# Attention and expert layer in one kernel: the third and fourth flips moved around the output projection

**Profiler page.** The page is one execution under the profiler, slowest core; times in us unless marked ns, Lnnn a source line. Parts: engine busy times, 40 slices in busy tenths (PEclk is TensorE's granted clock), DMA queues, the critical chain, the costliest instruction groups (busy, mean ns, idle before and its releaser), DMA issues.

```text
span 1058.6 us, 19590 instructions
## 1 busy us (share of the span) xinstructions
PE 1010.7 (95%) x6990; PEld 929.4 (88%) x6990; DVE 751.6 (71%) x2115; ACT 663.5 (63%) x1415; POOL 400.3 (38%) x484
## 2 busy tenths in 40 slices
PE   7999999999999999999999899998999999999995
PEld 5789878888878898888888799997999999999985
DVE  5887866787767787667878654437745778878895
ACT  6877667777767777677777542334334566566683
POOL 4555454455453544545454400000370132232232
PEclk9999999999999999999999999999999999999998
DMA  9500000000000000000002116664574132232221
GB/s 296 134 1 16 2 15 17 16 1 16 15 2 16 15 17 1 16 16 8 9 11 71 46 31 225 227 228 161 182 264 86 41 57 45 41 57 45 36 46 20
DMA packets 51376, 67.44 MB, mean 64 GB/s; under 512 B 9168, under 2 KB 47056, under 8 KB 50128
## 3 DMA queue, kind: packets, MB, share of 16 engines
q1 hardware_dynamic: 44128, 56.74, 16.8%
q0 software_dynamic: 7152, 9.46, 5.6%
HBM read 42.79 MB, written 23.40 MB: 63 GB/s over the span
## 4 chain that ended last, share of the span: by engine, by line
PE 70%; issue 10%; DVE 9%; ACT 5%; POOL 4%; DMA 0%; POOLq 0%; DVEq 0%; ACTq 0%
PE scores L1462 6%; PE shared L1462 5%; PE scores L1464 5%; PE scores L1463 5%; PE shared L1464 5%; PE shared L1463 5%; PE flip L1549 5%; PE summed L1462 4%; PE summed L1463 4%; PE summed L1464 4%; PE mixed L1462 4%; PE mixed L1463 3%; PE mixed L1464 3%; PE flip L1464 3%; PE flip L1462 3%
## 5 line engine op out<-in xcount | busy, mean ns | idle before, releaser
L544 POOL TENSOR_TENSOR probs<-probs,rinv 128x256 f32<-128x256 f32 (+3 forms) x252 | 179.2, 742 | 175.3 <-DVE rinv L1010 175.3
L986 DVE CUSTOM_DVE_ANT_0 probs<-scores,mask 128x256 f32<-128x256 f32 (+3 forms) x252 | 119.1, 490 | 73.1 <-issue 73.1
L677 ACT ACTIVATE probs<-probs,nbias,rq 128x256 f32<-128x256 f32 (+3 forms) x252 | 163.9, 652 | 0.2 <-DVE nbias L1003 0.2
L612 POOL DMA_INDIRECT out<-y,meta x39 | 66.0, 1693 | 189.4 <-DVE y L1300 182.0
L904 DVE TENSOR_TENSOR pT_lo<-flip,pT_hi 128x512 fp32r<-128x512 f32 x160 | 103.9, 682 | 20.2 <-ACT pT_hi L683 20.1
L521 POOL TENSOR_TENSOR rq<-ssq,power 128x4 f32<-128x4 f32 x80 | 82.4, 1030 | 93.8 <-DVE ssq L995 93.8
L904 DVE TENSOR_TENSOR ew_lo<-resident,ew_hi 128x1024 fp32r<-128x1024 f32 (+3 forms) x114 | 113.5, 997 | 1.2 <-ACT ew_hi L691 1.0
L683 ACT ACTIVATE pT_hi<-flip 128x512 fp32r<-128x512 f32 x160 | 88.9, 596 | 21.8 <-PE flip L1549 21.4
L691 ACT ACTIVATE ew_hi<-resident 128x1024 fp32r (+6 forms) x114 | 97.7, 872 | 4.7 <-PE shared L1464 2.6
L691 ACT ACTIVATE h_hi<-h 128x512 fp32r<-128x512 f32 (+1 forms) x96 | 53.6, 559 | 69.6 <-DVE h L1037 69.6
L1549 PE MATMUL flip<-ident,probs 128*128 128x128 f32 x636 | 87.8, 276 | 8.8 <-POOL probs L544 4.9
(11 more groups left out here) (248 smaller groups left out, 3357.5 us busy)
## 6 DMA issues: line engine op xcount, KB each, us to landing
resident<-experts SPq DMA_DIRECT2D x9, 1920.0 KB, 8.1
slots_dram<-rows_out SPq DMA_DIRECT2D x2, 2120.0 KB, 19.1
xb<-x2n_dram SPq DMA_DIRECT2D x16, 256.0 KB, 7.1
out<-y SPq DMA_DIRECT2D x16, 256.0 KB, 2.2
xb<-slots_dram SPq DMA_DIRECT2D x16, 256.0 KB, 3.2
x_tok<-x SPq DMA_DIRECT2D x16, 128.0 KB, 2.2
probs<-Wq SPq DMA_DIRECT2D x8, 256.0 KB, 5.4
x_dram<-rows_out SPq DMA_DIRECT2D x16, 128.0 KB, 1.7
```

Source lines behind the costliest of these rows:

```text
L544: pool.tensor_tensor(row, row, scale, ALU.mult).then_inc(s_probs, 1)
L612: pool.indirect_dma_start(out=out, out_offset=bass.IndirectOffsetOnAxis(ap=meta[:, r, EXPERTS:META].bitcast(mybir.dt.int32), axis=0), in_= ...
L677: nc.scalar.activation(row, row, ACT.Exp, bias=nbias[:, u, h:h + 1], scale=rq[:, s % KV, h:h + 1], accum_out=rowsum[:, u, h:h + 1]).then_i ...
L986: nc.vector.tensor_tensor_reduce(out=probs_of(s, h), in0=scores[p % 2][:, 0:n_keys], in1=mask[:, SEQ - n_keys:SEQ], scale=1.0, scalar=-3.0 ...
```

**Starting point.**

| | before |
|---|---|
| time, median of 3 runs | 1060.31 us (1060.19 to 1060.47) |
| time of the profiled execution | 1060.31 us |
| its span | 1058.6 us |
| TensorE matmul busy | 1010.7 us (95%) |
| VectorE busy | 751.6 us (71%) |
| ScalarE busy | 663.5 us (63%) |
| GpSimd busy | 400.3 us (38%) |

**Task.**

```python
def attention(x, Wq, Wk, Wv, Wo, gq, gk):     # 16 heads, 4 key heads, head size 128
    q = rms_norm((x @ Wq).reshape(B, S, 16, 128), gq)
    k = rms_norm((x @ Wk).reshape(B, S, 4, 128), gk)
    v = (x @ Wv).reshape(B, S, 4, 128)
    k, v = repeat(k, 4), repeat(v, 4)
    attn = softmax(where(causal, q @ k.T * 128 ** -0.5, -inf))
    return (attn @ v).reshape(B, S, 2048) @ Wo

x = x + attention(layernorm(x), ...)
x = x + experts(layernorm(x), ...)            # 8 experts of inner size 640, top 2, and 2 shared ones
```

**Modification.** In steps with four key blocks and g below 3, the fourth flip goes behind the output projection and the late fill. In the g = 3 steps with three or four key blocks, the middle fill goes ahead of the third and fourth flips, and the projection stays in front of both. Only TensorE's order is changed; with one or two key blocks it stays as it was.

```diff
                 elif t:
                     project_out(t - 1, g)
-                for j in range(2, keys):
-                    flip_tile(m, j)
                 if g == KV - 1:
                     for f in middle(s):
                         fill(f)
-                elif t:
+                for j in range(2, min(keys, 3)):
+                    flip_tile(m, j)
+                if g < KV - 1 and t:
                     project_out(t - 1, g)
                 for f in late(s):
                     fill(f)
+                for j in range(3, keys):
+                    flip_tile(m, j)
                 for j in range(keys):
                     mix(m, j)
```

**After the run.** The kernel now needs 0.67% less time.

| | before | after |
|---|---|---|
| time, median of 4 runs each | 1060.39 us (1060.19 to 1061.37) | 1052.64 us (1051.89 to 1053.19) |
| span of the profiled execution | 1058.6 us | 1050.5 us |
| TensorE matmul busy | 1010.7 us (95%) | 1006.4 us (96%) |
| VectorE busy | 751.6 us | 751.8 us |
| ScalarE busy | 663.5 us | 663.4 us |

The ratio is 0.9933, 95% interval 0.9919 to 0.9947: 7.7 us faster.

The account below looks back on a forecast made before the run. The prediction took TensorE to bound the attention part, with only its short idle times to win. From 1060.3 us, less 3 and 2, plus 1, it forecast about 1056.3 us, range 1054.0 to 1059.6.

Parts of the forecast that it names:

- The wait for pT_lo in the mixes: Third mix in g = 3 steps: 4.4 us of waits vanish at four blocks, 0.3 us stays at three; about 3 us gained.
- The waits of the flips for their banks: Transposes in g = 3 and g = 0 steps find free banks: 0.2 to 0.3 us in some eight steps, about 2 us.
- The charge of 1 us for ScalarE's later work: Steps with g below 3: fourth flip about 1.6 us later moves back exponentials and next query copy; 1 us lost.
- The rival outcome: Late fourth copy delays exponentials and row maxima in twelve steps, 0.5 us each, 6 us: 1061.5 us; no chance of its own.

**Why the prediction had the direction and cause right and the size too small.**

**The main cause is a mismatch of order between two engines.** In a step TensorE transposes the probabilities in one to four blocks (flips), ScalarE copies out the high part of each, VectorE writes the low part (pT_lo), and TensorE multiplies both with the values (mixes); the query fill is the projection of the next queries, which ScalarE copies out too. In the last step of a tile (g = 3) TensorE issued flips three and four ahead of the query fill, while ScalarE was programmed to copy out the fill first. The flips' high copies began 3.17 us after the flips; behind the fill TensorE had only the first two mixes to fill that time, and idled 0.52 us for the third block's pT_lo. With the fill issued first the copies begin after 0.70 us. In the traces the four-block steps of this kind fell from 13.06 to 11.93 us (three of them) and the three-block ones from 10.00 to 9.55 (four), 5.2 us. With this part of the change alone (the fill ahead of flips three and four, all else as before) the kernel took 1054.31 us beside 1058.72 for the kernel before. That it is the mismatch, and not the later place of the flips, is shown by the kernel with TensorE's old order and ScalarE's copies put ahead of the fill's: its g = 3 steps lost 5.8 us and it took 1052.82 us beside the same 1058.72.

The Trainium skill, in "TensorE: Matmul & The Clock Gate", section "Architectural detail: the array is 16× 32×32, not 1× 128×128", says that ScalarE and VectorE take their work strictly first in, first out. The trace agrees: the flips were done by about 448.3 us, and their copies still began only at 450.24, behind the fill's at 449.75.

**The wait for pT_lo in the mixes: right in kind, too small.** The prediction counted about 3 us, from 4.4 us of such waits in eight places and 0.3 us that should stay at three blocks. One of the eight places, 0.7 us, lies in the closing part, which the change doesn't touch; seven steps had the wait, 3.7 us in all. Yet fill and mixes together lost 0.72 us in each of the three four-block steps and 0.45 in each of the four three-block ones, 4.0 us. At four blocks the wait went but for 0.22 us in the row of the third mix's weight load; at three blocks the mixes took 2.51 us where 2.05 is reached with no wait, so 0.46 us stayed, a little more than forecast. What was undersized is what a wait costs. The prediction took it by the idle time in the row, 0.52 us, but from start to start the third mix came 0.68 us late and the matmul behind it another 0.11. Of these 0.79 us, 0.16 stayed, and the fill gained 0.09: 0.72.

**The waits of the flips for their banks: right.** A flip goes into one of two banks and waits until the low copy of the flip two before it is written. The prediction counted about 2 us, 0.2 to 0.3 us in eight steps. Measured were 0.40 us (0.18 ahead of the pair, 0.22 in it) in three g = 3 steps and 0.16 us in four others: 1.8 us in seven steps.

**The charge of 1 us for ScalarE's later work: wrong, there was none.** The prediction held that the fourth flip, 1.6 us later in the steps before the last of a tile (g below 3), would push back ScalarE's exponentials and the query copy behind it. The four-block steps with g = 1 took 10.44 us against 10.43, those with g = 2 10.51 against 10.49. With the fourth flip alone moved, no step from the fourth on grew by more than 0.05 us against the profile of before, but for one by 0.08 us at 66 us, ahead of any that the edit touches; the kernel took 1059.44 us beside 1058.72, the same within the interval. ScalarE was busy 63% of the span and the last mix comes over 2 us behind the flip, so the delay most likely ended in idle time. The rival outcome, 0.5 us lost in this way in each of twelve steps, had the same premise and falls with it; there are ten such steps, and none lost more than 0.02 us.

So the order was worth 4.0 + 1.8 = 5.8 us where 4 were forecast. By itself that would have given about 1054.5 us from the 1060.3 of before, just inside the range.

**What took the time out of the range is the granted clock, which the prediction put at nothing, without a reason.** The profile of before has a stretch behind 70 us and one near 600 us where TensorE was granted 1.2 GHz (a granted clock of 0.51 from 70 to 72 us), at 1.49 and 1.40 us; the profile after has neither, and instead 0.57 us more in the start: 2.3 us of the 8.1 between the spans. The first lies ahead of every changed step. In both kernels TensorE was busy 2.07 of the 4 us before it, and the clock fell in one of them alone. Three more kernels are the same up to there: with the g = 3 part alone the stretch was missing, with the fourth flip alone and with ScalarE's order changed it was there. The kernel before with 16 more matmuls at its start, and no other change, had a span of 1056.5 us without this stretch; the kernel with the g = 3 part alone had the one in the closing part. And the kernel before by itself went from 1057.57 to 1061.71 us in 21 later runs, with a granted clock of 0.993 or 0.994 in the five fastest and 0.990 or 0.991 in the five slowest, while the three runs known at the prediction lay within 0.3 us, all at 1060.19 us or above. That the forecast started from the slow side of this scatter was no part of its reasoning: from the median of the 21 runs, 1058.72 us, the 5.8 us of the order lead to 1052.9 us. The Trainium skill, in the same page's section "What's actually happening", says of the slow matmuls at a kernel's start "And it's run-variable"; the start of these profiles agrees: the granted clock from 16 to 36 us was 0.91 in the kernel before, 0.83 in the kernel after and 1.00 in the one with ScalarE's order changed, which are all the same up to there.

What stays open: whether the change also makes the stretch near 600 us rarer. It was present in the profiles of the kernel before, of the one with 16 more matmuls, of the two with a part of the change and of the one with ScalarE's order changed, and missing in that of the full change alone. One profile each doesn't tell. Nor do they tell what decides whether the clock falls behind the same idle stretch.

**What to carry to other kernels.**

Where engines work through fixed orders, lay them side by side: an engine that issues B before A for a consumer programmed to take A before B has gained nothing by being early, and waits downstream grow. Look for a long gap between a producer's row and its consumer's, here 3.17 us where 0.70 is normal; either order may be changed. With three blocks the better one let other work cover the whole way (a gain of 0.83 against 0.45 us); with four it was the other one, which took the waits for the banks away too (1.13 against 0.82 us). Price such a change by the length of whole steps, at one clock, and add the spread of the clock to the range, however closely three runs agree.

**What was not expected of the hardware.**

- The mixes of a step lost 0.63 us where the idle time in the row was 0.52; the fill behind the flips took 1.47 us against 1.38 behind the projection, and the flips with their bank wait 1.01 against 0.79 without any idle time shown between their matmuls, only in the rows of their weight loads (0.23 and 0.18 us). Short waits hide in the length of groups.
- The same idle stretch (TensorE busy for 2.07 of 4 us) was followed by 1.2 GHz in one execution and 2.4 GHz in another, for 1.5 us of difference.
- Holding back the fourth flip by about 1.6 us, and all of ScalarE's work behind it, cost nothing: no step with this change grew by more than 0.02 us.
